# Recurrence layer: the output projection in another order, two more slots for h, and the statistics moved behind the fractions

## The chip, the cores and the metric

The kernel runs as one program on the 8 NeuronCores of one Trainium2 chip; each core computes its own 4 of the 32 images. The metric is the device time in microseconds (us) of the slowest core. Engines are named PE (TensorE), DVE (VectorE), ACT (ScalarE), POOL (GpSimd) and SP (the queue that issues most DMAs).

## What is computed

Four layers run one after another on x (32 images, 192 channels, 64x64 pixels, float32), each as `x = x + layer(group_norm(x))`. Layers 1 and 3 are Fourier layers, layer 0 is a convolution. The change is in layer 2, the recurrence (RWKV's WKV scan, forward and backward over the 4096 pixels of an image):

```
k, v, r = xs @ Wk.T, xs @ Wv.T, xs @ Wr.T
x_bi = 0.5 * (wkv_scan(real_w, u, k, v) + flip(wkv_scan(real_w, u, flip(k), flip(v))))
h = sigmoid(r) * x_bi
h = (h - mean(h)) * rsqrt(var(h) + 1e-5) * ln_g + ln_b      # over the 192 channels
out = h @ Wo.T
```

## The kernel before

**Tiling.** A core's 4 images are 2 pairs. The 2 x 192 = 384 channel rows of a pair are 3 tiles of 128 partitions: tile 0 holds channels 0 to 127 of the first image, tile 1 (`MIDDLE`) the last 64 of the first and the first 64 of the second, tile 2 the other 128 of the second. The tokens are 8 chunks of 512.

**Recurrence.** A pair has 48 units, 16 for each tile: unit u is one chunk in one direction. Units 0 to 7 of a tile are first visits of its chunks (k and v must be projected too), units 8 to 15 second visits, where the two directions are joined. For unit v, PE projects k and v of unit v+2 (`keys_and_values`), then runs a step of the output stage (`final`), then `fractions(v)` (denominator and, on second visits, numerator, 2 or 4 products), then products of the gate. ACT makes the exponentials of unit v+1 (`exps`), and the inverse of the denominator as exp(-ln) (`invert`, L1503 and L1505). DVE runs the scans (`top_scan` L1751, `past_scan` L1783) and, one unit late, the division (`divide`: L1803 on first visits, L1799 on second), then `join` and `gating`. Each engine's order is the order of this code; semaphores join them.

**Slots.** A divided chunk stays in a slot of `h` until its second visit is done and ACT's queue has stored it (`store_h`, L1520). `SLOTS` is 9, and slots are taken in turn by `slot_of`; `divide` waits for the store of the slot's last user (`h_stored`). `ratio` has three buffers.

**Output stage.** It goes through 8 blocks of 512 tokens of a pair, in frames of 5 steps (`FRAME`). h of all three tiles comes back by DMA (`load_h`, L1396, two buffers `h_again`). PE takes the mean of h in step 1 and of its squares in step 2 (`statistic`, L1654 and L1656), ACT squares the mean in step 3 (L1546), DVE makes the variance (L1843, L1846), ACT its log and the exponentials that spread it (L1549, L1527, L1534). PE projects h with `wo` before the normalisation (`result`: L1612, L1614, L1616), and DVE scales, adds x and takes statistics (`final_result`: L1828, L1830, L1834) for one tile in each of the next frame's steps 0, 1 and 2. The three banks of `final_ps` go round: step 1 waits until DVE has read the first result of the block before, step 2 the second, the results the third.

**Where it lies.** Pair 0's output stage runs in steps 0 to 42 of pair 1's recurrence. Pair 1's begins at its own unit 44 (`EARLY`) and goes on alone after unit 47. SP first loads half of the next layer's input (3 MB, L1442) and then block by block: store the block's result (L1407), load h two blocks on, load x.

## Time and profile before

| | us |
|---|---|
| median of 3 runs (2618.92 to 2620.87) | 2620.43 |
| the profiled execution's own time | 2619.95 |
| its span on the slowest core, core 1 | 2618.2 |
| the recurrence layer in that span, about | 1440 to 2290 |
| DVE busy in the whole span | 2027.6 (77%) |
| PE busy in the whole span | 2169.2 (83%) |

The span runs from the first to the last instruction of a core; 1.75 us of the execution's time lie around it. Trace times count from the span's start. A float32 product of 512 columns is two records of PE.

### The profile page before, as it was taken

Reading aid. Unit: us, or ns where it says so; the run is one execution under the profiler, and the core shown is the slowest. Engines: PE = TensorE matmul, PEld = TensorE weight load, DVE = VectorE, ACT = ScalarE, POOL = GpSimd, SP = SyncE. Lnnn points to the kernel's source line nnn. Section 1 sums busy time; section 2 is a strip of 40 time slices with the busy share of each in tenths; the row PEclk is TensorE's granted clock in tenths of the full one; section 3 lists DMA queues with packets and bytes.
Section 4 is the critical chain, followed back from the end, with each engine's and each line's share of the span. In section 5 each row is a group of like instructions: output and inputs, shape, how many; then the busy total and the mean of one; then the engine's idle time right before and its main releaser. Section 6 shows DMA issues by size and latency. Waiting matters only on the chain. (4 is left out here: it accounts for less than half of the span.)

```text
span 2618.2 us, 64475 instructions; the slowest of 8 cores (2597.6 to 2618.2 us)
## 1 busy us (share of the span) xinstructions
PE 2169.2 (83%) x26828; PEld 1505.3 (57%) x26828; DVE 2027.6 (77%) x4439; ACT 1641.1 (63%) x2505; POOL 399.8 (15%) x915
## 2 busy tenths in 40 slices
PE   2899999999999999585675779888898977785765
PEld 2799999999999955275552332333332332275553
DVE  5899999999999546565665699999999996665554
ACT  4999999999999622143431476776767775434422
POOL 2444444444444200000000000000000000000000
PEclk9999999999999989897778799999999998987777
DMA  8777777777777523340255100103121216650235
GB/s 272 233 236 238 238 239 236 241 237 240 235 240 235 190 77 129 123 149 1 86 204 171 49 16 17 61 9 129 41 101 41 101 45 207 204 173 1 68 126 169
DMA packets 117314, 380.00 MB, mean 145 GB/s; under 512 B 10272, under 2 KB 23328, under 8 KB 114208
## 3 DMA queue, kind: packets, MB, share of 16 engines
q1 hardware_dynamic: 110112, 363.30, 42.0%
q10 hardware_dynamic: 6912, 12.59, 1.2%
q8 instruction: 212, 3.47, 0.6%
q14 instruction: 78, 0.64, 0.1%
HBM read 312.50 MB, written 63.36 MB: 144 GB/s over the span
## 5 line engine op out<-in xcount | busy, mean ns | idle before, releaser
L273 ACT ACTIVATE stat_patches<-stat_patches,stat_shift,stat_rstd 128x384 f32<-128x384 f32 x1024 | 635.3, 693 | 85.5 <-POOL stat_shift L259 85.3
L412 DVE BATCH_NORM_STATS2 stat_raw<-stat_patches 64x6 f32<-64x384 f32 x1024 | 489.7, 536 | 24.4 <-DMA stat_patches<-patches 24.3
L302 PE MATMUL stat_conv_ps<-stat_patches,held 128*64 128x64 f32 x12288 | 414.9, 225 | 7.1 <-ACT stat_patches L273 4.9
L302 PEld LDWEIGHTS stat_conv_ps<-stat_patches,held 128*64 128x64 f32 x12288 | 385.6, 139 | 12.2 <-ACT stat_patches L273 5.8
L319 PE MATMUL stat_gram_ps<-stat_y 128*128 128x129 f32 x2048 | 297.2, 288 | 0.0
L319 PEld LDWEIGHTS stat_gram_ps<-stat_y 128*128 128x128 f32 x2048 | 248.2, 191 | 17.5
L279 ACT ACTIVATE stat_y<-stat_conv_ps 128x384 f32<-128x384 f32 x256 | 217.8, 851 | 5.1 <-PE stat_conv_ps L302 5.1
L446 DVE COPY stat_y<-stat_conv_ps 128x384 f32<-128x384 f32 x256 | 210.8, 824 | 7.5 <-PE stat_conv_ps L302 7.4
L257 POOL TENSOR_TENSOR stat_rstd<-stat_var,stat_half 128x8 f32<-128x8 f32 x128 | 212.9, 1663 | 10.7
L1783 DVE TENSOR_TENSOR_SCAN wkv_past<-wkv_own,wkv_past,wkv_gap 128x512 f32<-128x512 f32 x168 | 214.5, 1277 | 0.0
L1685 PE MATMUL wkv_frac_ps<-wkv_past,wkv_past_diag 128*128 128x512 f32 x288 | 160.5, 640 | 62.3 <-DVE wkv_past L1783 62.2
L324 PE MATMUL stat_gram_ps<-stat_y 128*64 128x65 f32 x2048 | 173.9, 228 | 0.0
L323 PE MATMUL stat_gram_ps<-stat_y 128*64 128x64 f32 x2048 | 173.7, 228 | 0.0
L1008 PE MATMUL f_vec_ps<-f_planes,f_conv 64*64 64x256 f32 x768 | 87.7, 569 | 97.8 <-DVE f_again L1197 63.5
L323 PEld LDWEIGHTS stat_gram_ps<-stat_y 128*64 128x64 f32 x2048 | 138.4, 137 | 31.1
L1686 PE MATMUL wkv_frac_ps<-wkv_own,wkv_ident 128*128 128x512 f32 x288 | 151.9, 610 | 0.0
L1685 PEld LDWEIGHTS wkv_frac_ps<-wkv_past,wkv_past_diag 128*128 128x128 f32 x288 | 48.1, 193 | 161.4 <-DVE wkv_past L1783 124.8
L324 PEld LDWEIGHTS stat_gram_ps<-stat_y 128*64 128x64 f32 x2048 | 138.4, 137 | 0.0
L1491 ACT ACTIVATE wkv_own<-wkv_gap,wkv_col 128x512 f32<-128x512 f32 x96 | 69.2, 721 | 99.3 <-DVE wkv_gap L1757 98.4
L1751 DVE TENSOR_TENSOR_SCAN wkv_top<-wkv_col,wkv_top,wkv_kvg 128x512 f32<-128x512 f32 x96 | 123.3, 1285 | 6.8 <-ACT wkv_kvg L1481 6.5
L1503 ACT ACTIVATE wkv_ratio<-wkv_frac_ps 128x512 f32<-128x512 f32 x96 | 57.0, 594 | 106.1 <-PE wkv_frac_ps L1686 106.0
L74 POOL TENSOR_TENSOR f_gn_rstd<-f_gn_var,f_gn_half 128x3 f32<-128x3 f32 x4 | 3.4, 848 | 746.8 <-DVE f_gn_sq L87 746.8
(274 smaller groups left out, 4219.8 us busy)
## 6 DMA issues: line engine op xcount, KB each, us to landing
stat_patches<-patches SPq DMA_DIRECT2D x256, 768.0 KB, 4.7
f_again<-after SPq DMA_DIRECT2D x24, 768.0 KB, 5.6
held<-after SPq DMA_DIRECT2D x20, 768.0 KB, 7.9
after<-wkv_h ACTq DMA_DIRECT2D x48, 256.0 KB, 2.1
wkv_h_again<-after SPq DMA_DIRECT2D x16, 768.0 KB, 8.2
after<-f_again SPq DMA_DIRECT2D x12, 768.0 KB, 5.6
out<-f_again SPq DMA_DIRECT2D x12, 768.0 KB, 6.9
held<-L_toeplitz SPq DMA_DIRECT2D x1, 6144.0 KB, 25.0
```

The source lines that it names most:

```text
L257: pool.tensor_tensor(rstd[:, d % 2, :], var[:, :], half[:, :], ALU.pow).then_inc(scale_steps, 1)
L273: ins = act.activation(at, at, ACT.Relu, bias=shift[:, n // 2 % 2, k:k + 1], scale=rstd[:, n // 2 % 2, k:k + 1])
L279: act.activation(to, of, ACT.Copy).then_inc(read_act, 1)
L302: ins = pe.matmul(conv_ps[64 * image:64 * image + 64, b % BANKS, PATCHES * c:PATCHES * (c + 1)], toeplitz[:, CHUNK * (s % CHUNKS) + GROUP ...
L319: ins = pe.matmul(bank[:, 0:2 * B3 + 1], here[:, n, 0:2 * B3], here[:, n, B3:CH + 1], start=(n == 0), stop=(n == PATCHES - 1), skip_group_ ...
L323: pe.matmul(bank[0:64, CORNER:CORNER + B3], a, a, start=False, stop=(n == PATCHES - 1), skip_group_check=True)
L324: ins = pe.matmul(bank[64:128, CORNER:CORNER + B3 + 1], c, here[:, n, 2 * B3:CH + 1], start=False, stop=(n == PATCHES - 1), skip_group_che ...
L412: ins = dve.bn_stats(raw[:, s % 2, image * JOBS + g, :], patches[0:64, s % BUFFERS, image, GROUP * g:GROUP * (g + 1), :].rearrange("p c n ...
L446: dve.tensor_copy(to, of).then_inc(read_dve, 1)
L1685: pe.matmul(frac_ps[:, which, :], past_diag[:, t, :], past[:, d, which, :], start=True, stop=False)
L1686: pe.matmul(frac_ps[:, which, :], ident[:, :], own[:, u % 3, which, BODY[d]], start=False, stop=True)\
L1783: dve.tensor_tensor_scan(flip(d, past[:, d, which, :]), flip(d, own[:, u % 3, which, SHIFTED[d]]), flip(d, gap[:, u % 2, :]), past[:, d, w ...
```

## The change

It does five things.

1. `SLOTS` goes from 9 to 11, and `ratio` from three buffers to two.
2. In the output stage PE makes the results of tiles 0 and 2 together in step 3 (`ends`): one full product each into two banks, then the middle tile's two 64-row halves (rows 0 to 63 for tile 0, rows 64 to 127 for tile 2) one after the other into those banks. Before, tiles 0 and 2 each had a product of all 128 rows of the middle tile.
3. The middle tile's result comes last, in step 4 (`middle`). Before, the order was tile 0 (step 3), tile 1 (step 4), tile 2 (step 1 of the next frame). DVE's `final_result` follows the new order, `IN_TURN = (0, 2, 1)`.
4. `ends` waits between its first and second product for the mean to be squared (`squared`), `middle` for the variance (`var_ready`).
5. For the last pair's own output stage, PE's `final` stands behind `fractions` in the units 44 to 47, no longer ahead of it.

```
-    SLOTS = STEPS + 1
+    SLOTS = STEPS + 3
+    IN_TURN = (0, 2, 1)
...
-        ratio = sb("ratio", [P, 3, 2, T])
+        ratio = sb("ratio", [P, 2, 2, T])
...
             def invert(i, u):
-                below = ratio[:, u % 3, 0, :]
+                below = ratio[:, u % 2, 0, :]
                 act.wait_ge(frac_made, fractions_made(i, u, 0))
-                if u >= 3:
-                    act.wait_ge(folded, i * folds(UNITS) + folds(u - 3) + 1)
+                if u >= 2:
+                    act.wait_ge(folded, i * folds(UNITS) + folds(u - 2) + 1)
...
-            def result(i, b, t):
-                if t == 0:
-                    pe.wait_ge(out_ready, i * BLOCKS + b * TILES)
-                elif t == 1:
-                    pe.wait_ge(squared, i * 2 * STEPS + 2 * b + 2)
-                else:
-                    pe.wait_ge(var_ready, i * 2 * STEPS + 2 * b + 1)
-                channels(final_bank(i, b, 2 + t), wo, t, lambda s: h_again[:, b % 2, s, :]).then_inc(out_made, 1)
+            def ends(i, b):
+
+                pe.wait_ge(out_ready, i * BLOCKS + b * TILES)
+                pe.matmul(final_bank(i, b, 2), wo[:, BLOCK[0, 0], :], h_again[:, b % 2, 0, :], start=True, stop=False)
+                pe.wait_ge(squared, i * 2 * STEPS + 2 * b + 2)
+                pe.matmul(final_bank(i, b, 3), wo[:, BLOCK[2, 2], :], h_again[:, b % 2, 2, :], start=True, stop=False)
+                for n, t, half in ((2, 0, slice(0, 64)), (3, 2, slice(64, 128))):
+                    pe.matmul(final_bank(i, b, n), wo[half, BLOCK[MIDDLE, t], :], h_again[half, b % 2, MIDDLE, :], start=False, stop=True)\
+                        .then_inc(out_made, 1)
+
+            def middle(i, b):
+
+                pe.wait_ge(var_ready, i * 2 * STEPS + 2 * b + 1)
+                channels(final_bank(i, b, 4), wo, MIDDLE, lambda s: h_again[:, b % 2, s, :]).then_inc(out_made, 1)
...
             def final(i, v):
                 b, f = divmod(v, FRAME)
-                if f == 1 and b > 0:
-                    result(i, b - 1, 2)
                 if b < STEPS:
                     if f in (1, 2):
                         statistic(i, b, f - 1)
-                    elif f in (3, 4):
-                        result(i, b, f - 3)
+                    elif f == 3:
+                        ends(i, b)
+                    elif f == 4:
+                        middle(i, b)
...
                     if before is not None and v < FINAL_UNITS:
                         final(before, v)
-                    if i == pairs - 1 and v >= EARLY:
-                        final(i, v - EARLY)
                     fractions(i, v)
                     for n in GATE_PRODUCTS.get(r, ()):
                         product(i, gate_job(t, n), wr, t, GATES[n])
+                    if i == pairs - 1 and v >= EARLY:
+                        final(i, v - EARLY)
...
-            def final_result(i, b, t):
-                m = b * TILES + t
+            def final_result(i, b, n):
+                m, t = b * TILES + n, IN_TURN[n]
...
-                bank = final_bank(i, b, 2 + t)
+                bank = final_bank(i, b, 2 + n)
```

First place, PE at the end of pair 1's recurrence, units 45 and 46, before: `wkv_ones` marks the statistics, `wkv_frac_ps` the fractions.

```order
L1654 MATMUL wkv_final_ps<-wkv_h_again,wkv_ones 128x512
L1656 MATMUL wkv_final_ps<-wkv_h_again,wkv_ones 64x512 x2
L1685 MATMUL wkv_frac_ps<-wkv_past,wkv_past_diag 128x512
L1686 MATMUL wkv_frac_ps<-wkv_own,wkv_ident 128x512
L1685 MATMUL wkv_frac_ps<-wkv_past,wkv_past_diag 128x512
L1686 MATMUL wkv_frac_ps<-wkv_own,wkv_ident 128x512
L1654 MATMUL wkv_final_ps<-wkv_squares,wkv_ones 128x512
L1656 MATMUL wkv_final_ps<-wkv_squares,wkv_ones 64x512 x2
```

The same place of PE in the changed kernel, from the fractions of unit 45 on:

```order
L1692 MATMUL wkv_frac_ps<-wkv_past,wkv_past_diag 128x512
L1693 MATMUL wkv_frac_ps<-wkv_own,wkv_ident 128x512
L1692 MATMUL wkv_frac_ps<-wkv_past,wkv_past_diag 128x512
L1693 MATMUL wkv_frac_ps<-wkv_own,wkv_ident 128x512
L1661 MATMUL wkv_final_ps<-wkv_h_again,wkv_ones 128x512
L1663 MATMUL wkv_final_ps<-wkv_h_again,wkv_ones 64x512 x2
```

The fractions of unit 45 stood behind the first statistic and now stand ahead of it; the same holds for units 46 and 47 and what follows.

Second place, DVE's divisions of units 16 to 19 of pair 1, which are the first four chunks of tile 1, with the semaphores that they wait for; before:

```order
L1803 TENSOR_TENSOR wkv_h<-wkv_ratio 128x512 [waits wkv_h_stored8,wkv_inverse]
...
L1803 TENSOR_TENSOR wkv_h<-wkv_ratio 128x512 [waits wkv_h_stored0,wkv_inverse]
...
L1803 TENSOR_TENSOR wkv_h<-wkv_ratio 128x512 [waits wkv_h_stored1,wkv_inverse]
...
L1803 TENSOR_TENSOR wkv_h<-wkv_ratio 128x512 [waits wkv_h_stored2,wkv_inverse]
```

And in the changed kernel:

```order
L1810 TENSOR_TENSOR wkv_h<-wkv_ratio 128x512 [waits wkv_h_stored8,wkv_inverse]
...
L1810 TENSOR_TENSOR wkv_h<-wkv_ratio 128x512 [waits wkv_h_stored9,wkv_inverse]
...
L1810 TENSOR_TENSOR wkv_h<-wkv_ratio 128x512 [waits wkv_h_stored10,wkv_inverse]
...
L1810 TENSOR_TENSOR wkv_h<-wkv_ratio 128x512 [waits wkv_h_stored0,wkv_inverse]
```

Slot 0, whose last user is the last chunk of tile 0 to be stored (unit 15), is wanted by unit 19 instead of unit 17.

Third place, PE in a frame of the output stage after the recurrence, before (one whole frame):

```order
L1654 MATMUL wkv_final_ps<-wkv_h_again,wkv_ones 128x512
L1656 MATMUL wkv_final_ps<-wkv_h_again,wkv_ones 64x512 x2
L1654 MATMUL wkv_final_ps<-wkv_squares,wkv_ones 128x512
L1656 MATMUL wkv_final_ps<-wkv_squares,wkv_ones 64x512 x2
L1612 MATMUL wkv_final_ps<-wkv_h_again,wkv_wo 128x512
L1614 MATMUL wkv_final_ps<-wkv_h_again,wkv_wo 128x512
L1612 MATMUL wkv_final_ps<-wkv_h_again,wkv_wo 128x512
L1616 MATMUL wkv_final_ps<-wkv_h_again,wkv_wo 64x512 x2
L1612 MATMUL wkv_final_ps<-wkv_h_again,wkv_wo 128x512
L1614 MATMUL wkv_final_ps<-wkv_h_again,wkv_wo 128x512
```

And in the changed kernel:

```order
L1661 MATMUL wkv_final_ps<-wkv_h_again,wkv_ones 128x512
L1663 MATMUL wkv_final_ps<-wkv_h_again,wkv_ones 64x512 x2
L1661 MATMUL wkv_final_ps<-wkv_squares,wkv_ones 128x512
L1663 MATMUL wkv_final_ps<-wkv_squares,wkv_ones 64x512 x2
L1637 MATMUL wkv_final_ps<-wkv_h_again,wkv_wo 128x512
L1639 MATMUL wkv_final_ps<-wkv_h_again,wkv_wo 128x512
L1641 MATMUL wkv_final_ps<-wkv_h_again,wkv_wo 128x512 x2
L1613 MATMUL wkv_final_ps<-wkv_h_again,wkv_wo 128x512
L1617 MATMUL wkv_final_ps<-wkv_h_again,wkv_wo 64x512 x2
```

Two full products over the middle tile (both L1614) became two products of 64 rows each (L1641), and the two end tiles now come ahead of the middle one.

## Rows read from the trace of the kernel before

**Rows 1.** The slowest core: span and mean granted TensorE clock.

```profile
core 1: 2618.2 us, clock 0.921
```

**Rows 2.** Busy time by stretch: pair 0, pair 1, its end.

```profile
core 1: us, PE busy (x) PEld busy (x) DVE busy (x) ACT busy (x) POOL busy (x), PEclk, DMA share, GB/s
1480.00:1800.00 320.00, 269.85 (x627) 101.16 (x625) 314.00 (x462) 228.12 (x374) 0.85 (x1) 0.97 0.13 46
1800.00:2160.00 360.00, 322.90 (x791) 117.41 (x792) 347.72 (x510) 259.60 (x418) 0.00 (x0) 1.00 0.17 61
2160.00:2200.00 40.00, 26.72 (x60) 8.96 (x58) 28.36 (x41) 20.70 (x32) 0.00 (x0) 0.87 0.54 191
```

**Rows 3.** DVE's waits for a slot: total, times, longest; the longest in the timeline.

```profile
DVE wkv_h L1803 <- DMA after<-wkv_h: 5.2, 2, 4.6
...
1954.43 0.69 DVE L1803 TENSOR_TENSOR wkv_h<-wkv_ratio 128x512 f32<-128x512 f32 x1 [4.62 <-DMA after<-wkv_h]
```

**Rows 4.** Timeline behind that wait, unit 19 (start, us, idle before it).

```profile
1961.98 1.12 PE L1685 MATMUL wkv_frac_ps<-wkv_past,wkv_past_diag 128*128 128x512 f32 x2 [1.40 <-DVE wkv_past L1783]
...
1964.68 0.63 ACT L1505 ACTIVATE wkv_ratio<-wkv_ratio 128x512 f32<-128x512 f32 x1
...
1968.17 0.66 DVE L1803 TENSOR_TENSOR wkv_h<-wkv_ratio 128x512 f32<-128x512 f32 x1
```

**Rows 5.** Timeline at the end of pair 1's recurrence.

```profile
2176.21 2.07 PE L1654 MATMUL wkv_final_ps<-wkv_h_again,wkv_ones 128*128 128x512 f32 x2 [10.28 <-DMA wkv_h_again<-after]
...
2179.71 1.13 PE L1685 MATMUL wkv_frac_ps<-wkv_past,wkv_past_diag 128*128 128x512 f32 x2
...
2183.52 0.69 DVE L1799 TENSOR_TENSOR wkv_ratio<-wkv_frac_ps,wkv_ratio 128x512 f32<-128x512 f32 x1 [7.71 <-PE wkv_frac_ps L1686]
...
2184.42 1.12 PE L1654 MATMUL wkv_final_ps<-wkv_squares,wkv_ones 128*128 128x512 f32 x2 [1.01 <-ACT wkv_squares L1541]
...
2186.48 1.12 PE L1685 MATMUL wkv_frac_ps<-wkv_past,wkv_past_diag 128*128 128x512 f32 x2
...
2190.02 1.02 PE L1612 MATMUL wkv_final_ps<-wkv_h_again,wkv_wo 128*128 128x512 f32 x2
...
2191.74 1.02 PE L1685 MATMUL wkv_frac_ps<-wkv_past,wkv_past_diag 128*128 128x512 f32 x2
...
2193.65 0.60 ACT L1503 ACTIVATE wkv_ratio<-wkv_frac_ps 128x512 f32<-128x512 f32 x1 [3.89 <-PE wkv_frac_ps L1686]
```

**Rows 6.** Timeline, one frame of the output stage alone.

```profile
2218.97 1.12 PE L1612 MATMUL wkv_final_ps<-wkv_h_again,wkv_wo 128*128 128x512 f32 x2
...
2219.09 0.60 ACT L1546 ACTIVATE wkv_spread<-wkv_final_ps 128x512 f32<-128x512 f32 x1 [4.43 <-PE wkv_final_ps L1656]
...
2220.79 1.02 PE L1612 MATMUL wkv_final_ps<-wkv_h_again,wkv_wo 128*128 128x512 f32 x2
...
2222.75 1.12 PE L1612 MATMUL wkv_final_ps<-wkv_h_again,wkv_wo 128*128 128x512 f32 x2
...
2222.87 0.70 DVE L1828 TENSOR_TENSOR wkv_final_ps<-wkv_final_ps,wkv_spread 128x512 f32<-128x512 f32 x1 [2.00 <-PE wkv_final_ps L1616]
...
2225.71 0.75 DVE L1830 SCALAR_TENSOR_TENSOR wkv_kvg<-wkv_final_ps,wkv_col,wkv_kvg 128x512 f32<-128x512 f32 x1
...
2226.61 1.10 PE L1654 MATMUL wkv_final_ps<-wkv_squares,wkv_ones 128*128 128x512 f32 x2
...
2228.76 0.60 ACT L1546 ACTIVATE wkv_spread<-wkv_final_ps 128x512 f32<-128x512 f32 x1 [2.60 <-PE wkv_final_ps L1656]
```

**Rows 7.** Products of 64 rows in pairs, and of 128 rows, 128 columns each.

```profile
1207.75 5.75 PE L950 MATMUL f_vec_ps<-f_spatial,f_spatial_in 128*128 128x128 f32 x50
...
1242.33 1.95 PE L906 MATMUL f_vec_ps<-f_trans,f_half_way 64*128 64x128 f32 x32
```

**Rows 8.** PE in two stretches: length, busy, granted clock, DMA share, GB/s.

```profile
2184.00:2213.00 29.00, 24.87 (x62) 1.00 0.35 107
...
2238.00:2244.00 6.00, 5.71 (x8) 0.50 1.00 322
```

More of the change, by code:

```diff
@@ L1788, in fractions @@
                 dve.wait_ge(sums, i * 4 * UNITS + 4 * u + 4)
-                dve.scalar_tensor_tensor(out=ratio[:, u % 3, 1, :], in0=past[:, d, 1, :], scalar=col[:, PAST, t:t + 1],
+                dve.scalar_tensor_tensor(out=ratio[:, u % 2, 1, :], in0=past[:, d, 1, :], scalar=col[:, PAST, t:t + 1],
                                          in1=own[:, u % 3, 1, BODY[d]], op0=ALU.mult, op1=ALU.add).then_inc(fraction, 1)
@@ L1794, in divide @@
                 slot, used, uses = slot_of(t, c)
-                over = ratio[:, u % 3, 1, :]
+                over = ratio[:, u % 2, 1, :]
                 if second(u):
@@ L1798, in divide @@
                     dve.wait_ge(frac_made, fractions_made(i, u, 1))
-                    dve.tensor_tensor(over, frac_ps[:, 1, :], ratio[:, u % 3, 0, :], ALU.mult).then_inc(folded, 1)
+                    dve.tensor_tensor(over, frac_ps[:, 1, :], ratio[:, u % 2, 0, :], ALU.mult).then_inc(folded, 1)
                     return
@@ L1802, in divide @@
                 dve.wait_ge(h_stored[slot], (i * uses + used) * 16)
-                dve.tensor_tensor(h[:, slot, :], over, ratio[:, u % 3, 0, :], ALU.mult).then_inc(folded, 1)
+                dve.tensor_tensor(h[:, slot, :], over, ratio[:, u % 2, 0, :], ALU.mult).then_inc(folded, 1)
             def join(i, u):
@@ L1809, in join @@
                     dve.wait_ge(folded, i * folds(UNITS) + folds(u) + 1)
-                    dve.tensor_tensor(chunk, chunk, ratio[:, u % 3, 1, :], ALU.add).then_inc(folded, 1)
+                    dve.tensor_tensor(chunk, chunk, ratio[:, u % 2, 1, :], ALU.add).then_inc(folded, 1)
             def gating(i, u):
```

2 lines of the change are left out of this document (1 added, 1 removed).

## The prediction

> **What bounds the kernel now.** I read the spans first, to know which core sets the time: core 1, 2618.2 us [rows 1]. All cores run the same code, so its layer is read in stretches. In the recurrence DVE is the bound: it is busy 314.0 of 320 us with pair 0 and 347.7 of 360 us with pair 1, where PE has 322.9 and ACT 259.6 [rows 2]. What shortens PE's work there gains nothing by itself; only what DVE waits for counts. At the end, 2160 to 2200, DVE is busy for 28.4 of 40 us only [rows 2], so a wait sets the pace. I then went through DVE's waits. Two of them carry the argument.
>
> The first is a division that waits for its slot: DVE stands 4.62 us at 1954.43, behind the store of the slot's last user, and such waits come to 5.2 us in 2 times, so the other, in pair 0, is 0.6 [rows 3]. The second is at the end of the recurrence: DVE stands 7.71 us before 2183.52 for the fractions of unit 45 [rows 5]. PE is not slow there: it stands 10.28 us for h of the output stage's first block, which lands at 2176.2, and unit 45's fractions are queued behind that statistic [rows 5].
>
> Behind unit 47 the output stage runs alone, and there I looked for the loop that closes. From ACT's square of the mean at 2219.09 over variance, log and two half exponentials DVE comes to its first scaling at 2222.87; its second result ends at 2225.71 + 0.75 = 2226.46; that frees the bank for the second statistic at 2226.61, whose end releases the next square at 2228.76 [rows 6]. That is 9.67 us a frame, and PE's results (from 2218.97 on) are not a link of it. They only just fit: PE's ten products fill the frame.
>
> **The change, part by part.**
>
> *Two more slots.* Unit 17 of pair 1 takes slot 9 instead of slot 0, and slot 0 is wanted two units later, some 13 us: pair 0's 48 units take 320 us, 6.7 each [rows 2]. The wait ended 4.62 us late, so it is gone in both pairs: -4.6 and -0.6, -5.2 in all. What is late next? Unit 19's division at 1968.17 would come at 1963.55. Its inverse ends today at 1964.68 + 0.63 = 1965.31, but 1.40 us of that is PE's own wait for DVE's scan, so it could end at 1963.9 [rows 4]: DVE would wait 0.4 us. In the changed kernel PE comes to this unit earlier: step 1 of the frame, three units ahead, loses the result of tile 2 (1.82 us for two full products [rows 6]), and step 3 grows by the third slot of `ends`, about 0.96 us; net 0.9 earlier, which covers the 0.4. Bounds: 5.2 if all of it is kept, 4.2 if the 0.4 comes back and the wait in pair 0 is filled by another. I take 5.2.
>
> *Two `ratio` buffers.* The inverse of unit u now waits for the division of u-2. DVE divides u-2 ahead of the first scan of u, and PE needs that scan for the denominator which the inverse reads; so the wait is always over: nothing. DVE's own writes stand in order behind its reads: nothing.
>
> *The end tiles together.* Two full products take 1.82 us, a full one with two halves side by side 1.96 us [rows 6], so a product takes about 0.86 and a change between full and split array about 0.1. Whether halves by rows run side by side, as halves by columns do, no row of this layer shows. The Fourier layer's do: 32 records of 64 rows take 1.95 us, 0.061 each, against 5.75 us for 50 records of 128 rows, 0.115 each [rows 7]. So the two 64-row products take one product's time, and `ends` costs 3 x 0.86 + 0.2 = 2.8 us against 3.6 before; at worst, one after the other, 3.6. In the recurrence DVE's 97% hides this; in the frames alone the loop above does. So a saving of 0.7 us in each of 16 frames, 11 us of PE's time, is worth nothing by itself. If that cover were gone, it would be worth at most 7 x 0.7 = 5 us in the last seven frames. In the units with step 3 the fractions stand up to 1 us later; the divisions there come long enough after their inverse (2.9 us at unit 19 [rows 4]).
>
> The Trainium skill, TensorEngine Tiling (Array Packing), Key Properties, says that a change of the tiling mode drains the engine. The frame has one such change more than before, and the rows make it 0.1 us; were a drain far dearer here, PE would become a link of the 9.67 us loop, and the page gives a reason to look at exactly that.
>
> *The order and the waits of `ends` and `middle`.* DVE's second result is now tile 2, whose spread ACT makes ahead of the middle tile's; its third is the middle tile. Neither is late in the frames alone: DVE runs its three results back to back from 2222.87. `ends` waits for the squared mean, which PE reaches 0.86 us after its start; in the frames alone ACT starts it 0.12 us after PE and takes 0.60 [rows 6], so it is there. Banks are freed in the same order. The loads of h and x are issued behind DVE's third result, as before. Nothing, then, for the 9.67 us loop.
>
> *The last output stage behind the fractions.* This is the large one. h of block 0 still lands at 2176.2. Today, from there to ACT's logarithm of unit 47 at 2193.65, PE does: statistic 3.5 us (2176.21 to 2179.71), fractions of unit 45 and a wait for the squares 4.7 us (to 2184.42), second statistic 2.06 (to 2186.48), fractions of unit 46 3.54 (to 2190.02), the first result 1.72 (to 2191.74), and half the fractions of unit 47 1.91 [rows 5]: 17.44 us. In the changed kernel unit 45's fractions are made while the load is under way, ACT has the squares ready behind unit 46's fractions, and the first result stands behind unit 47's. What is left is 3.5 + 3.54 + 2.06 + 1.91 = 11.0 us. So ACT's logarithm comes at 2187.2, and everything behind it, the chain of the frames alone, comes 17.4 - 11.0 = 6.4 us earlier, less about 0.1 for a semaphore more. DVE keeps up, since it gets its 7.71 us back. Bounds: if the exponentials of unit 47, which now stand behind ACT's wait for block 0's h, hold DVE up, the first result's 1.7 us is lost again and 4.6 stay; if PE, now idle for about 3 us and not 10.28, keeps its full clock, the first statistic takes 2.0 and not 3.5 us, and it is 7.8. I take 6.3.
>
> **The sum.** -5.2 - 6.3 = -11.5 us, against the profiled execution's 2619.95 (span 2618.2 and 1.75 around it) 2608.5, and against the median, 0.5 above it, 2608.9. I say 2609. The bounds, -4.2 - 4.6 = -8.8 and -5.2 - 7.8 = -13.0, give 2607.4 to 2611.6.
>
> **The rivals.**
>
> *Only the end gains.* DVE loses elsewhere what the slot gave: PE has 322.9 us for 360 in pair 1 [rows 2], and the margin behind the wait is down to a few tenths [rows 4]. For it: that margin. Against it: the next frame steps have more room than they need, and a lost 0.4 doesn't repeat. It gives -6.3: 2614.
>
> *Only the slots gain.* What the end gives is given back where the frames wait for their loads: each load of h is issued behind the results of the block two ahead. For it: the traffic is dense, with a DMA share of 1.00 from 2238 to 2244 [rows 8]. Against it: the loads follow the results, so they come earlier too. It gives -5.2: 2615.
>
> *The 64-row products run one after the other.* Then the change doesn't do what it says, and PE has no less to do. For it: no row of this layer. Against it: rows 7. As PE's results are no link of the loop, it costs at most the 0.4 at unit 19 and some tenths in the frames: 2610.
>
> *Slower: the clock falls in the frames alone.* PE gets 0.7 us or more of idle time in each frame. Behind a wait its records show 0.50 of full speed, 1.2 of 2.4 GHz, where a full frame has 1.00 [rows 8]. At half speed the frame's remaining 9.0 us of PE work take 17.9 instead of the loop's 9.67: +8.2 us a frame, and from 1.4 such frames on it eats the 11.5 us. Two of them give -11.5 + 16.4: 2625. Against it: between 2184 and 2213 PE is idle for 4.1 of 29 us at 1.00 [rows 8]. One more statistic of 2.0 us at half speed costs just 2 us.
>
> The Trainium skill, TensorE: Matmul & The Clock Gate, What's actually happening, holds that the slow clock is the default and activity lifts it, which is how such a fall would come about; the rows above show both levels.
>
> **How the numbers follow.** Forecast 0.55; only the end 0.13; only the slots 0.10; one after the other 0.07; the clock 0.05; and 0.10 for a gain above 13 us, when the full clock and the smaller waits of DVE come together. The likeliest gives 2609. For 8 in 10 the range goes up to the two half gains, 2615, and down to 2604. About 0.2% (5.2 us) is what a measurement of this kernel can tell from no change; the edge lies at 2615.2, so the half gains fall around it: faster 0.84, same 0.11, slower 0.05.
>
> **What would show each step.** Right: no wait of DVE for a store of h in the units 16 to 18; no long wait of DVE for unit 45's fractions, with PE's wait for the load behind them; from the landing of block 0's h to the logarithm of unit 47 about 11 us; frames without a load wait still 9.67 us, with PE idle for 0.7 us ahead of the first statistic; the two 64-row products in about 0.9 us. Wrong: frames that differ from 9.67, a clock at 0.50 in more stretches of the frames, or new waits of DVE for the inverse in units 16 to 22.

## The result and the profile after

The changed kernel takes 2612.36 us (median of 7 runs, against 2620.43 of before beside it); the ratio over comparable runs is 0.9964 [0.9951, 0.9976], that is -9.4 us (-6.3 to -12.8). The forecast was -11.5, 2609. (In some executions, whatever the kernel, one die runs slower; ratios leave these out, medians don't.) The profiled execution took 2608.61 us; the slowest core in it is now core 4:

```profile
core 1: 2600.8 us, clock 0.921
core 4: 2606.8 us, clock 0.921
```

Cores differ by 16 us and change places from run to run, so I compare core 1 with core 1 for places, and medians over all 8 cores for lengths. The lengths are taken between starts of DVE's divisions and scalings: the layer from the first division of pair 0 to the last scaling of the last block, the frames alone from block 0's first scaling to that last one. The 2.1 us between unit 47's division and block 0's first scaling stand in no column but the layer's.

| us, median of 8 cores | pair 0 | pair 1, units 0 to 44 | units 44 to 47 | frames alone | layer |
|---|---|---|---|---|---|
| before | 329.4 | 353.3 | 27.9 | 83.7 | 796.4 |
| changed | 327.2 | 351.6 | 18.9 | 85.1 | 786.3 |

The gain lies at the end of the recurrence, 9.0 us; only 1.7 came out of the 44 units that two more slots were to shorten. (Medians don't add up exactly.) Pair 0 lies between 327.2 and 329.3 us in all kernels below; four of them have the same pair 0 (e4_slots_behind, e8, e10 and e12) and spread over 2 us, so I read nothing from it.

**The same stretches as [rows 2]**, core 1 of the changed kernel:

```profile
core 1: us, PE busy (x) PEld busy (x) DVE busy (x) ACT busy (x) POOL busy (x), PEclk, DMA share, GB/s
1480.00:1800.00 320.00, 268.48 (x625) 100.21 (x623) 314.86 (x464) 229.89 (x374) 0.85 (x1) 0.97 0.13 46
1800.00:2160.00 360.00, 323.59 (x793) 114.26 (x794) 348.75 (x511) 259.99 (x421) 0.00 (x0) 0.99 0.18 61
2160.00:2200.00 40.00, 34.02 (x84) 11.04 (x82) 34.61 (x52) 25.46 (x38) 0.00 (x0) 0.96 0.67 237
```

In the last stretch DVE has 34.6 us to do instead of 28.4 and PE 34.0 instead of 26.7, at a clock of 0.96 instead of 0.87: work has moved into the hole. In pair 1 DVE gained one microsecond only.

**DVE's waits** between 1480 and 2170 (total, times, longest), to be held against [rows 3]:

```profile
DVE wkv_top L1758 <- ACT wkv_kvg L1482: 4.5, 8, 1.5
DVE wkv_ratio L1806 <- PE wkv_frac_ps L1693: 2.1, 1, 2.1
DVE wkv_own L1781 <- ACT wkv_gap L1497: 1.5, 3, 1.1
DVE wkv_h L1810 <- ACT wkv_ratio L1506: 1.1, 2, 0.9
```

No line names a store of h any more: the 5.2 us are gone. The waits for k and v (L1482) were there before, 3.6 us in 6 times, and have grown; the ones for the inverse (L1506) are new, and so is the one of 2.1 us for unit 14's fractions (L1806; 0.4 us on the seven other cores), of which more below. The divisions of units 16 to 20 (L1810) and the scan ahead of the last of them:

```profile
1942.08 0.67 DVE L1810 TENSOR_TENSOR wkv_h<-wkv_ratio 128x512 f32<-128x512 f32 x1
1950.46 0.67 DVE L1810 TENSOR_TENSOR wkv_h<-wkv_ratio 128x512 f32<-128x512 f32 x1
1957.85 0.67 DVE L1810 TENSOR_TENSOR wkv_h<-wkv_ratio 128x512 f32<-128x512 f32 x1
1965.15 0.69 DVE L1810 TENSOR_TENSOR wkv_h<-wkv_ratio 128x512 f32<-128x512 f32 x1 [0.89 <-ACT wkv_ratio L1506]
1970.77 1.29 DVE L1758 TENSOR_TENSOR_SCAN wkv_top<-wkv_col,wkv_top,wkv_kvg 128x512 f32<-128x512 f32 x1 [0.69 <-ACT wkv_kvg L1482]
1974.35 0.67 DVE L1810 TENSOR_TENSOR wkv_h<-wkv_ratio 128x512 f32<-128x512 f32 x1
```

Unit 17 comes 8.38 us behind unit 16, where it came 13.08 behind before (1954.43 in [rows 3], less 1941.35); that is the whole 4.7. But unit 19 now takes 7.30 and not 6.33 (1968.17 in [rows 4], less 1961.84), and unit 20 takes 9.20 and not 8.44.

**The end of pair 1's recurrence**, held against [rows 5]:

```profile
2172.74 1.12 PE L1661 MATMUL wkv_final_ps<-wkv_h_again,wkv_ones 128*128 128x512 f32 x2 [0.99 <-DMA wkv_h_again<-after]
...
2174.80 1.13 PE L1692 MATMUL wkv_frac_ps<-wkv_past,wkv_past_diag 128*128 128x512 f32 x2
...
2178.34 1.02 PE L1661 MATMUL wkv_final_ps<-wkv_squares,wkv_ones 128*128 128x512 f32 x2
...
2180.30 1.13 PE L1692 MATMUL wkv_frac_ps<-wkv_past,wkv_past_diag 128*128 128x512 f32 x2
...
2182.32 0.60 ACT L1504 ACTIVATE wkv_ratio<-wkv_frac_ps 128x512 f32<-128x512 f32 x1 [4.24 <-PE wkv_frac_ps L1693]
```

PE waits 0.99 us for h where it waited 10.28, since it makes unit 45's fractions meanwhile. From the landing to ACT's logarithm of unit 47 it is 2182.32 - 2172.74 = 9.6 us (17.44 before, 11.0 forecast): statistic 2.06, fractions 3.54, statistic 1.96, half the fractions 2.02. Against the forecast the first statistic is the difference, 2.06 instead of 3.5, as PE kept its full clock. Core 4, the slowest, had not kept it:

```profile
2171.78 2.02 PE L1661 MATMUL wkv_final_ps<-wkv_h_again,wkv_ones 128*128 128x512 f32 x2 [2.77 <-DMA wkv_h_again<-after]
...
2175.54 0.69 DVE L1781 TENSOR_TENSOR wkv_own<-wkv_own,wkv_kvg 128x512 f32<-128x512 f32 x1 [3.15 <-ACT wkv_gap L1497]
...
2183.01 0.60 ACT L1504 ACTIVATE wkv_ratio<-wkv_frac_ps 128x512 f32<-128x512 f32 x1 [4.24 <-PE wkv_frac_ps L1693]
```

Behind 2.77 us of waiting the same two records take 2.02 us instead of 1.12, and the chain 11.2 us. Here DVE also waits 3.15 us for the exponentials of unit 47, which stand behind ACT's own wait for h. This is the wait that the prediction made its lower bound of, but it costs nothing: PE goes through the chain without a gap. Units 44 to 47 take 24 us on this core and on core 3, and not 18 to 20, since h lands there 9.7 and 10.4 us behind DVE's division of unit 44, where it is 5.5 to 7.3 us on the six others, and since the chain runs partly at half clock.

**The same chain on all cores.** From PE's first statistic to ACT's logarithm of unit 47 it takes 17.4 to 18.9 us before, 18.6 in the median, and core 1 with its 17.44 is the shortest of the eight: on the others PE stays longer at half clock. The longest, core 5 of before:

```profile
2169.55 2.08 PE L1654 MATMUL wkv_final_ps<-wkv_h_again,wkv_ones 128*128 128x512 f32 x2 [9.13 <-DMA wkv_h_again<-after]
...
2173.46 2.08 PE L1685 MATMUL wkv_frac_ps<-wkv_past,wkv_past_diag 128*128 128x512 f32 x2
...
2188.43 0.60 ACT L1503 ACTIVATE wkv_ratio<-wkv_frac_ps 128x512 f32<-128x512 f32 x1 [3.89 <-PE wkv_frac_ps L1686]
```

In the changed kernel it takes 9.6 us on six cores and 11.1 and 11.2 on the two others, 9.6 in the median. The medians differ by 9.0 us, the whole gain of units 44 to 47; the landing of h, seen from unit 44's division, moved by 0.3 us only.

**The frames alone**, held against [rows 6]:

```profile
2183.49 0.58 ACT L1547 ACTIVATE wkv_spread<-wkv_final_ps 128x512 f32<-128x512 f32 x1
2183.84 1.02 PE L1637 MATMUL wkv_final_ps<-wkv_h_again,wkv_wo 128*128 128x512 f32 x2
...
2185.65 1.13 PE L1641 MATMUL wkv_final_ps<-wkv_h_again,wkv_wo 64*128 64x512 f32 x4
...
2186.71 1.12 PE L1613 MATMUL wkv_final_ps<-wkv_h_again,wkv_wo 128*128 128x512 f32 x2
...
2193.16 0.60 ACT L1547 ACTIVATE wkv_spread<-wkv_final_ps 128x512 f32<-128x512 f32 x1 [2.60 <-PE wkv_final_ps L1663]
...
2201.45 2.08 PE L1661 MATMUL wkv_final_ps<-wkv_h_again,wkv_ones 128*128 128x512 f32 x2 [3.30 <-DMA wkv_h_again<-after]
```

From square to square it is 2193.16 - 2183.49 = 9.67 us, the loop of [rows 6]. The end tiles take 2186.71 - 2183.84 = 2.87 us (forecast 2.8), the two 64-row products from 2185.65 on 1.06 of it. What makes a frame longer than 9.67 is in the last row: PE waits for the load of h, and here comes back at half clock.

The Trainium skill, TensorEngine Tiling (Array Packing), Key Properties, says that a change of the tiling mode drains the engine. The trace agrees, at a small price: three products of 0.86 are 2.58, so the changes of mode make up at most 0.29 of the 2.87 us.

### The profile page after: what moved, and what is told of

Same layout as the page of the kernel before. It is cut to its first block and busy times, and to the rows that moved or that the text cites. A ratio compares the mean times of both kernels' runs of the same rounds, so it can differ in the third digit from the quotient of the medians.

```text
span 2606.8 us, 64477 instructions; the slowest of 8 cores (2590.5 to 2606.8 us)
## 1 busy us (share of the span) xinstructions
PE 2162.2 (83%) x26828; PEld 1493.2 (57%) x26828; DVE 2029.1 (78%) x4439; ACT 1641.0 (63%) x2505; POOL 401.5 (15%) x915
## 5 line engine op out<-in xcount | busy, mean ns | idle before, releaser
L273 ACT ACTIVATE stat_patches<-stat_patches,stat_shift,stat_rstd 128x384 f32<-128x384 f32 x1024 | 635.3, 692 | 85.7 <-POOL stat_shift L259 85.7
L319 PEld LDWEIGHTS stat_gram_ps<-stat_y 128*128 128x128 f32 x2048 | 247.9, 191 | 17.4
```

The lines of the kernel that those rows point to most:

```text
L273: ins = act.activation(at, at, ACT.Relu, bias=shift[:, n // 2 % 2, k:k + 1], scale=rstd[:, n // 2 % 2, k:k + 1])
L319: ins = pe.matmul(bank[:, 0:2 * B3 + 1], here[:, n, 0:2 * B3], here[:, n, B3:CH + 1], start=(n == 0), stop=(n == PATCHES - 1), skip_group_ ...
```

## The theories and the experiments

Three things were to be explained: why 4.7 us at unit 17 became 1.7, why the end gave 9.0 and not 6.3, and what bounds the frames. My theory for the first was that the end tiles cost time in the recurrence, where PE has tile 0's and tile 2's products in step 3 and the middle tile's in step 4, 2.87 + 1.96 = 4.8 us in successive steps where it had 1.82 + 1.96 = 3.8, and nothing for the 1.82 us taken out of step 1. The rival was that the slots' gain is given back by itself, since DVE, coming earlier, finds PE and ACT not ready. The measured numbers of all runs:

| kernel | pair 1, units 0 to 44 | 44 to 47 | frames | layer | steps of units 4, 5, 14, 17, 19, 20 | ratio to before, timed |
|---|---|---|---|---|---|---|
| before | 353.3 | 27.9 | 83.7 | 796.4 | 6.33 8.44 6.80 13.07 6.33 8.44 | |
| changed | 351.6 | 18.9 | 85.1 | 786.3 | 6.91 8.84 7.32 8.38 7.30 9.19 | 0.9964 [0.9951, 0.9976] |
| e1_slots | 350.1 | 29.1 | 81.5 | 790.0 | 6.33 8.44 6.80 8.38 6.71 9.19 | 0.9983 [0.9969, 0.9997] |
| e2_behind | 353.1 | 18.9 | 83.8 | 786.2 | 6.33 8.44 6.80 12.71 6.33 8.44 | two runs only |
| e3_ends_behind | 355.5 | 19.0 | 84.9 | 791.5 | 6.92 8.84 9.63 11.72 6.33 8.44 | 1.0005 [0.9984, 1.0026] |
| e4_slots_behind | 349.9 | 18.7 | 81.2 | 780.9 | 6.33 8.44 6.81 8.38 6.71 9.19 | 0.9956 [0.9942, 0.9970] |
| e5_full_rows | 354.1 | 18.9 | 85.0 | 787.4 | 7.22 8.84 7.79 8.38 7.76 9.19 | 0.9966 [0.9952, 0.9979] |
| e7_ends3_middle1 | 353.4 | 19.1 | 84.9 | 787.7 | 6.58 8.44 7.56 8.41 6.88 8.44 | 0.9966 [0.9949, 0.9983] |
| e8_load_first | 350.1 | 20.1 | 74.6 | 773.7 | as e4_slots_behind | 0.9927 [0.9898, 0.9955] |
| e9_ends_load_first | 351.3 | 21.4 | 75.8 | 778.4 | as changed | 0.9915 [0.9894, 0.9935] |
| e10_h_before_held | 350.1 | 17.7 | 73.9 | 771.6 | | 0.9927 [0.9897, 0.9956] |
| e11_changed_again | 351.8 | 19.9 | 80.8 | 786.1 | | 0.9969 [0.9958, 0.9980] |
| e12_slots_behind_again | 350.0 | 23.4 | 85.7 | 788.9 | | 0.9957 [0.9943, 0.9970] |

Lengths are medians over the 8 cores of one profiled execution. The stretch of units 0 to 44 repeats to 0.2 us (changed 351.6 and 351.8; the same kernel without end tiles 349.9 and 350.0), the others don't: the frames of the one kernel behind e4 and e12 took 81.2 and 85.7. A change is therefore read from the first column where it lies there, and a single layer length is worth some 5 us either way.

### e1_slots: the two slots alone

```
-    SLOTS = STEPS + 1
+    SLOTS = STEPS + 3
...
-        ratio = sb("ratio", [P, 3, 2, T])
+        ratio = sb("ratio", [P, 2, 2, T])
```

> The kernel before with 11 slots and two ratio buffers, and nothing else of the change. Theory A (the slot wait is a real gain, and what is missing in the changed kernel was taken by the end tiles' step): unit 17's step is 4.4 to 5.1 us shorter on every core, the steps of units 4, 5 and 14 are those of before, those of 19 and 20 grow by 0.5 us at most together, and pair 1 from unit 0 to unit 44 is 4 to 5 us shorter; time 2616. Rival B (the shorter wait itself exposes PE's lateness): units 19 and 20 grow by 1.7 us as in the changed kernel, and the stretch is 3 us shorter; time 2617.5.

Units 0 to 44 fell by 3.2 us, 353.3 to 350.1. Unit 17 takes 8.38, 4.7 less; unit 19 gives back 0.38 and unit 20 0.75 with no end tiles in the program. So part of the loss is the slots' own: 1.1 us, between the 0.5 that theory A allowed and the 1.7 of rival B. A third unit takes back some too: unit 25, where DVE waits for ACT's spread, takes 10.8 us instead of 9.95 on seven of the eight cores here, and on three to five in the other kernels with 11 slots and the old projection (before: on one). Ratio 0.9983, -4.5 us [-0.8, -8.1]: inside it lies the forecast 5.2 as well as the 3.2 of the trace, so the columns decide.

### e2_behind: the last output stage behind the fractions, alone

```
-                    if i == pairs - 1 and v >= EARLY:
-                        final(i, v - EARLY)
                     fractions(i, v)
                     for n in GATE_PRODUCTS.get(r, ()):
                         product(i, gate_job(t, n), wr, t, GATES[n])
+                    if i == pairs - 1 and v >= EARLY:
+                        final(i, v - EARLY)
```

> The kernel before with the last pair's output step behind the fractions, and nothing else. Theory A (PE's order at the end is the larger part of the gain): units 44 to 47 take 18 to 24 us instead of 26 to 31 on every core, and the rest of the recurrence is that of before; time 2612. Rival B (the frames behind give it back at their load waits): the same units are shorter, but the seven frames grow by as much; time 2618 to 2620.

The 44 to 47 column falls from 27.9 to 18.9, as much as in the changed kernel, and the rest stands (353.1, 83.8). So all of the 9.0 us comes from this one part, and neither slots nor end tiles have a share in it. Only two runs could be compared, 2604.98 and 2608.86 us; that gives no ratio.

### e4_slots_behind: both, with the old output projection

The edits of e1_slots and of e2_behind together.

> The changed kernel without its end tiles: 11 slots and the output step behind the fractions, but the results of one tile each in the steps 3, 4 and 1 as before, with full products. Theory A (the end tiles together in step 3 cost DVE 2 to 3 us in pair 1): pair 1 from unit 0 to 44 is 2 to 3 us shorter than in the changed kernel, and the time is 2 to 3 us below it, 2608. Rival B (the end tiles are worth their 11 us of PE time somewhere): the time is above that of the changed kernel.

The two add up: 349.9 and 18.7. Its ratio, 0.9956, is as good as the changed kernel's or better, without the end tiles. Against the changed kernel it shows their price in the recurrence: 351.6 - 349.9 = 1.7 us more with them, a little under the 2 to 3 of theory A.

### e3_ends_behind: the end tiles without the slots

```
-    SLOTS = STEPS + 3
+    SLOTS = STEPS + 1
...
-        ratio = sb("ratio", [P, 2, 2, T])
+        ratio = sb("ratio", [P, 3, 2, T])
```

(against the changed kernel). The end tiles can't be tried with the last output stage ahead of the fractions: `ends` waits for the squared mean, in step 3 of frame 0, which is unit 47; ACT makes that square behind the inverse of unit 47, whose fractions would stand behind `ends` on PE. Each would wait for the other. This is read from the code; it wasn't run. Part 5 of the change is thus what makes part 2 possible.

> The changed kernel with 9 slots and three ratio buffers as before (end tiles together, middle tile last, output step behind the fractions). Theory A (the end tiles' step costs time in the recurrence): units 4, 5 and 14 are longer by 0.6, 0.4 and 0.5 us as in the changed kernel, unit 17 waits for its slot again, and the time is 1.5 us above that of the kernel with the output step behind the fractions alone. Rival B (the end tiles' step costs nothing): no more than 0.3 us apart from that kernel.

355.5 against 353.1 of e2_behind: the end tiles cost 2.4 us in the 44 units, in units 4 and 5 (+0.6, +0.4) and most in unit 14 (+2.8, against 0.5 expected); unit 17, with its slot wait, gives 1.0 back. What delays unit 14 is the wait of `ends` in unit 13. This is it in the changed kernel, core 1:

```profile
1902.26 1.28 ACT L1514 ACT_TABLE_LOAD   x1
1903.55 1.09 ACT L1514 ACTIVATE wkv_kvg<-wkv_job_ps 128x512 f32<-128x512 f32 x2
1904.66 1.28 ACT L1515 ACT_TABLE_LOAD   x1
1905.95 0.60 ACT L1547 ACTIVATE wkv_spread<-wkv_final_ps 128x512 f32<-128x512 f32 x1
...
1906.60 1.12 PE L1639 MATMUL wkv_final_ps<-wkv_h_again,wkv_wo 128*128 128x512 f32 x2 [2.91 <-ACT wkv_spread L1547]
...
1907.66 1.93 PE L1641 MATMUL wkv_final_ps<-wkv_h_again,wkv_wo 64*128 64x512 f32 x4
...
1909.52 1.98 PE L1692 MATMUL wkv_frac_ps<-wkv_past,wkv_past_diag 128*128 128x512 f32 x2
...
1923.81 0.69 DVE L1806 TENSOR_TENSOR wkv_ratio<-wkv_frac_ps,wkv_ratio 128x512 f32<-128x512 f32 x1 [2.10 <-PE wkv_frac_ps L1693]
```

PE stands 2.91 us between the first and the second product, until ACT has squared the mean (1905.95). Ahead of that square stand unit 12's two sigmoids of the gate, between two loads of ACT's tables of 1.28 us each; only this frame of the eight meets them, and in no other does the second product wait. The wait is 2.9 us on all eight cores. On core 1 PE then runs at half clock for a while (granted 0.50 from 1907.95 to 1911.20): 1.93 and 1.98 us for what takes 1.13 and 1.12 elsewhere. All that is queued behind, the fractions first, is late, and one unit on, DVE waits 2.10 us for them. The seven other cores keep the full clock behind the same wait; core 3:

```profile
1904.07 1.12 PE L1639 MATMUL wkv_final_ps<-wkv_h_again,wkv_wo 128*128 128x512 f32 x2 [2.87 <-ACT wkv_spread L1547]
...
1905.12 1.13 PE L1641 MATMUL wkv_final_ps<-wkv_h_again,wkv_wo 64*128 64x512 f32 x4
...
1919.62 0.69 DVE L1806 TENSOR_TENSOR wkv_ratio<-wkv_frac_ps,wkv_ratio 128x512 f32<-128x512 f32 x1 [0.41 <-PE wkv_frac_ps L1693]
```

So unit 14 takes 9.0 us on core 1 and 7.3 on the others, against 6.8 before: 2.2 us with the half clock, 0.5 without it. In e3_ends_behind seven cores of eight fell to half clock there (9.0 to 9.6 us), and one did not (7.3): that is the +2.8. In e11_changed_again it was two of eight. What decides whether the clock falls stays open. The old order has a wait here as well, but for DVE's scan and of 1.05 us, with the clock kept (e4_slots_behind, core 1):

```profile
1905.65 1.12 PE L1685 MATMUL wkv_frac_ps<-wkv_past,wkv_past_diag 128*128 128x512 f32 x2 [1.05 <-DVE wkv_past L1783]
...
1960.95 0.69 DVE L1803 TENSOR_TENSOR wkv_h<-wkv_ratio 128x512 f32<-128x512 f32 x1 [0.30 <-ACT wkv_ratio L1505]
```

Behind its wait PE has no gap in either kernel until unit 20, for some 60 us. What is added to it there is not hidden by anything: unit 19's division, last row, waits 0.30 us for the inverse here and 0.89 in the changed kernel.

### e5_full_rows: the middle tile's halves as products of 128 rows

```
-                for n, t, half in ((2, 0, slice(0, 64)), (3, 2, slice(64, 128))):
-                    pe.matmul(final_bank(i, b, n), wo[half, BLOCK[MIDDLE, t], :], h_again[half, b % 2, MIDDLE, :], start=False, stop=True)\
+                for n, t in ((2, 0), (3, 2)):
+                    pe.matmul(final_bank(i, b, n), wo[:, BLOCK[MIDDLE, t], :], h_again[:, b % 2, MIDDLE, :], start=False, stop=True)\
```

> The changed kernel with full 128-row products over the middle tile for both end tiles, one after the other, in place of the two 64-row halves. Theory A (the halves run side by side and save 0.8 us of PE's time in a frame; that saving is idle time in the frames alone, and idle time lets the clock fall): the end tiles' step takes 3.6 us of PE and not 2.85; in the recurrence units 4, 5, 19 and 20 of pair 1 lose another 0.5 to 1.5 us together; the seven frames alone are no longer than in the changed kernel, 83 to 85.5 us. Rival B (the halves don't save): all steps as in the changed kernel within 0.3 us.

The four records (L1641) at the same place, core 1, in the changed kernel and, below it, in this one:

```profile
1829.27 1.13 PE L1641 MATMUL wkv_final_ps<-wkv_h_again,wkv_wo 64*128 64x512 f32 x4
```

```profile
1829.26 1.88 PE L1641 MATMUL wkv_final_ps<-wkv_h_again,wkv_wo 128*128 128x512 f32 x4
```

1.13 against 1.88 us: the two halves by rows run side by side, and it saves 0.75 us, 0.7 forecast. It shows in units 4, 14 and 19 (7.22, 7.79 and 7.76 against 6.91, 7.32 and 7.30) and in the stretch, 354.1 against 351.6. So PE's time in step 3 is not hidden: of the 0.75 us, some 0.46 reach DVE in each of five frames of the eight (units 3 and 4 together, 14, 19, 25 and 29), 2.3 of the 2.5 us. In the frames alone, by the same edit, nothing changed (85.0, 85.1), as the forecast's loop has it.

### e7_ends3_middle1: the middle tile in step 1 of the next frame

```
             def final(i, v):
                 b, f = divmod(v, FRAME)
+                if f == 1 and b > 0:
+                    middle(i, b - 1)
...
                     elif f == 3:
                         ends(i, b)
-                    elif f == 4:
-                        middle(i, b)
```

> The changed kernel with the middle tile's product moved from step 4 to step 1 of the next frame, where tile 2's stood before. Theory A (what DVE loses behind unit 3 and unit 18 comes from PE having 4.8 us of results in two successive units instead of 3.8): units 4 and 5 are back within 0.3 us of the kernel before (6.33 and 8.44), units 19 and 20 at 6.7 and 9.2, and pair 1 from unit 0 to 44 takes 350 to 350.5 us. Unit 14 keeps its 0.5, since it comes from the wait for the squared mean. Rival B (the loss comes with the longer step 3 alone): units 4 and 5 stay at 6.9 and 8.8.

If two successive heavy steps are the trouble, parting them should heal it. The units behind step 4 do come back: unit 5 to 8.44, unit 4 from 6.91 to 6.58 and unit 19 from 7.30 to 6.88. (Unit 20's 8.44 is no gain of it: e1_slots has 9.19 there without end tiles, and here unit 18 has lost 0.9 just ahead.) But the whole stretch takes 353.4, 1.8 more than the changed kernel: units 13, 16 and 18 lose 0.6, 0.5 and 0.9 us against it and units 27 to 29 together 2.1. The loss moved to other units. And behind the wait of `ends`, 2.8 us, all eight cores fell to half clock. That the two heavy steps cost units 4 and 5 their time is confirmed; that this placing would get it back is refuted.

### e8_load_first: the load of h ahead of the store

```
+                if b + 2 < STEPS:
+                    load_h(i, b + 2)
                 store_result(i, b)
                 if b + 2 < STEPS:
-                    load_h(i, b + 2)
                     load_x_again(i, b + 2)
```

on e4_slots_behind, in SP's traffic of the last output stage; the loads of x stay behind.

> The kernel with 11 slots and the output step behind the fractions, single results as before, and in the last pair's frames h of the block two ahead is loaded ahead of the store of the block's result: the load then waits for PE's products and not for DVE's third result, which ends about 4 us later. Theory A (the frames alone are set by the 9.67 us loop and by loads of h that come late, with the fallen clock behind them): the waits for h in the frames fall from 5.8 us in the mean to under 2, the mean clock there goes to 1.00, and the seven frames take 71 to 76 us instead of 81.4; time 2596. Rival B (the frames are bound by the DMA traffic itself): the frames stay at 79 to 82 us, since the same bytes pass.

SP's queue and two of PE's first statistics on core 3 (start, us):

```profile
2190.14 0.36 SPq L1396 DMA_DIRECT2D wkv_h_again<-after  x1
...
2193.92 0.36 SPq L1407 DMA_DIRECT2D after<-wkv_kvg  x1
...
2199.56 1.02 PE L1655 MATMUL wkv_final_ps<-wkv_h_again,wkv_ones 128*128 128x512 f32 x2
...
2209.23 1.02 PE L1655 MATMUL wkv_final_ps<-wkv_h_again,wkv_ones 128*128 128x512 f32 x2
```

The load is issued 3.8 us ahead of the store, no statistic waits for h, PE keeps 1.00, and from statistic to statistic it is 9.67 us. The frames fell from 81.2 us (85.7 in e12) to 74.6, where seven frames of 9.67 and the last scalings, 4.2, make 71.9. PE's waits for h in them went from 5.8 to 1.8 us a core and their mean clock from 0.978 to 0.995. So in e4, and by e9_ends_load_first below in the changed kernel, it is the load of h that bounds the frames: each wait costs its own length and, where the clock falls, what comes after it. In before the same waits are in the trace; it was not tried there. The ratio, 0.9927, is -19 us for all three edits together, beyond the changed kernel's -9.4; the intervals touch (0.9955 and 0.9951).

### e9_ends_load_first: the same on the changed kernel

> The changed kernel with the same earlier loads of h. Theory A (the changed kernel's longer frames, 85.5 against 81.4 us, come from its idle PE and the clock that falls behind load waits): with the waits gone its frames are within 1 us of those of the other kernel with earlier loads, and what is left between the two is the recurrence's 1.7 us. Rival B (the end tiles lengthen the frames themselves): the frames stay 2 us or more longer than there.

Frames 75.8, layer 778.4, ratio 0.9915, -22 us, with an interval clear of the changed kernel's. With the loads in time, PE has its ten products less 0.75 us in each frame, and frames still take 9.67, at least five of the seven on every core. The saving on PE is worth nothing there, as forecast, and the idle time it makes doesn't take the clock down by itself: 0.980 in these frames (0.995 in e8), and each core still has one or two longer waits for h (1.1 to 5.4 us). The frames are 1.2 us longer than e8's, just outside theory A's 1 us and inside rival B's 2. The intervals of e8 and e9 overlap; which projection is better there can't be told from them.

### e10_h_before_held: h also ahead of the next layer's input

On e8_load_first, the half of the next layer's input (3 MB, `held`) is issued behind the first two loads of h and x:

```
-                early = slice(0, TOKENS // 2)
-                sp.dma_start(xn[:, :, early], out_rows[0, :, :, early]).then_inc(handed_on, 16)
                 for b in range(2):
                     load_h(i, b)
                     load_x_again(i, b)
+                early = slice(0, TOKENS // 2)
+                sp.dma_start(xn[:, :, early], out_rows[0, :, :, early]).then_inc(handed_on, 16)
```

> The kernel with 11 slots, the output step behind the fractions and the earlier loads of h; and the 3 MB load for the next layer is issued behind the loads of the first two blocks, not ahead of them. Theory A (what is left of the end of the recurrence, 18 us on some cores and 24 on others, hangs on when h of the first block lands, since the first statistic stands ahead of unit 46's fractions and PE starts it at the fallen clock): the units 44 to 47 take 18 to 19 us on all 8 cores, and the slowest core gains up to 5 us; time 2596 to 2600. Rival B (the load isn't what splits the cores): some cores still take 24 us; time as with the earlier loads alone, 2604.

Core 1, PE's first statistic of block 0 and ACT's logarithm of unit 47:

```profile
2168.25 1.02 PE L1655 MATMUL wkv_final_ps<-wkv_h_again,wkv_ones 128*128 128x512 f32 x2
...
2177.73 0.60 ACT L1504 ACTIVATE wkv_ratio<-wkv_frac_ps 128x512 f32<-128x512 f32 x1 [4.24 <-PE wkv_frac_ps L1687]
```

The statistic waits for nothing, and units 44 to 47 take 17.4 to 17.7 us on all eight cores, where e8_load_first, which differs in this one edit, had 18.2 to 24.4 (the changed kernel 17.9 to 24.3). What scattered there was the landing of h behind 3 MB. Over e8's 0.9927 the ratio shows no gain: the runs that it uses have a median of 2596.9 us, against e8's 2603.6 from three; layer 771.6, the shortest.

### e11_changed_again and e12_slots_behind_again

The changed kernel and e4_slots_behind once more, side by side.

> The changed kernel once more, to stand on one chip beside the kernel that leaves out its end tiles. Both theories: 2609 to 2613, 7 to 10 us below the kernel before.

> 11 slots and the output step behind the fractions with single results, once more, beside the changed kernel on the same chip. Theory A (the end tiles cost 1.7 us in the recurrence and 2 to 3 us of fallen clock in the frames): 3 to 6 us below the changed kernel. Rival B (the difference of the first runs was the chip's): within 2 us of it.

0.9969 and 0.9957, 3 us apart, with intervals that overlap as before, while the layers lie 2.8 us apart the other way; neither theory A nor rival B is decided by it. The 1.8 us in units 0 to 44 came again (351.8 and 350.0); the difference of 4 us in the frames (85.1 against 81.2) did not, it came out the other way (80.8 and 85.7). I had begun to believe that the end tiles make the frames alone longer, too; that stays unshown. With the loads in their old place, the length of a core's frames goes with its clock, 77 to 81 us where it is 1.00 and 84 to 87 where it is 0.94, and both go with when its loads land.

## Why the prediction was right, and where it was not

**The time** came as forecast in its sign and size, -9.4 (ratio) or -10.1 (layer) for -11.5, but out of two errors that offset each other: the recurrence gave 3.5 us too little (1.7 of 5.2), the end 2.7 too much (9.0 of 6.3). That the total came so close is luck.

**Two more slots, -5.2: too large by 2.** The wait at unit 17 is gone to the full, 4.7. The question "what is late next?" was asked, the 0.4 us at unit 19 was found, and then dropped. It came (0.38), and 0.75 more at unit 20, which the prediction did not look at. What the slots alone give is 3.2 us in pair 1 (e1 against before, e4 against e2: 353.1 - 349.9 = 3.2). The bound of 4.2 was thus too narrow: it allowed for one late unit, where two are late on every core and a third, unit 25, on some. For pair 0 nothing can be told.

**The end tiles, 0: the failed step.** "In the recurrence DVE's 97% hides this" and "net 0.9 earlier, which covers the 0.4" were wrong. Set against DVE's divisions, PE's fractions in the changed kernel (core 1, less e4's) are 1.06 us late in unit 15 (4.67 later, where DVE is 3.61 later), 0.67 early in unit 16, which loses tile 2's products, 0.48 late in unit 18 and 0.60 in unit 19. So the relief of 1.7 us and the growth of 1.15 us in step 3 are there, net some 0.5 early where 0.9 was forecast; but PE came to unit 16 already 1.06 late, from the `ends` of unit 13 and its wait, and, without a gap, carried it along. This is the same on the seven cores that kept the clock: there too DVE waits for unit 14's fractions, if only 0.4 us, so the wait of `ends` is enough for it. The prediction summed over three units and took PE's start for unchanged. At units 4 and 5 there is no relief at all, since block 0 has no result ahead of it in step 1. And the square of the mean, "there" by the frames alone ([rows 6]), is 2.91 us away at unit 13, where ACT has the gate's sigmoids and two table loads to do first. Cost: 1.7 to 1.8 us with the slots; 2.4 without, where seven cores fell to half clock.

**Halves side by side: right.** 2.87 us for the three slots of `ends` (2.8), 0.75 saved by the halves (0.7; e5). **`ratio` in two buffers: nothing seen.** No division or inverse waits for it in e1, whose units 4, 5 and 14 take what they took before.

**Behind the fractions, -6.3: right in mechanism, too small.** The link of 17.44 us became 9.6 on core 1, 7.8 less, which was the upper bound, by the clock that PE kept; core 4 at half clock had 11.2 for the 11.0 forecast. The rest of the 9.0 comes from reading the old chain on core 1 alone, the slowest core but the one with the shortest chain: the median core had 18.6 us to lose from. DVE's wait for unit 47's exponentials, of which the lower bound of 4.6 was made, came on three cores (0.9 to 4.1 us) and cost nothing, as PE's chain had no gap there; the two cores with 24 us, one of which set the kernel's time, have a late h instead.

**The frames alone, 0: right for the loop** (9.67 before, after, in e8 and in e9), and right that PE's results are no link of it. But of the 56 frames of the 8 cores only 20 were that short in before and 26 in the changed kernel; the others took 9.8 to 16.9 us, with PE waiting for the load of h, which the forecast left as it was. The rival of a falling clock is half true: half clock does occur behind waits for h, before and after, but not by the 0.7 us of idle time alone (e9: 0.980). The Trainium skill, TensorE: Matmul & The Clock Gate, What's actually happening, says that activity lifts the clock from its slow default; the trace agrees, with 2.08 us for two records behind 3.30 us of waiting and 1.13 without, though not every such wait brings the fall (2.9 us at unit 13: one core of eight). The rival "only the end gains" is nearest to what happened: 9.0 of the 10.1 us lie there.

**Still open:** pair 0's 2 us, what ties the unit 25 of some cores to the slots, whether the end tiles cost anything in the frames alone, what decides whether the clock falls behind a wait of 2.9 us, and which projection is better with the loads in time. By the trace the old projection is 1.7 us shorter in the recurrence; in the whole time the two can't be told apart.

## What to carry to other kernels

A chain that crosses a half clock has another length on every core; read it on all of them, not on the slowest alone (17.44 us there, 18.6 in the median). A busy share over 360 us doesn't hide anything in a particular unit: find where the engine last waited, and count its work and its new waits from there on (here it ran some 60 us without a gap, on 90% overall). Where a new wait is put into an in-order queue, look up what the other engine has to do at each place where it will occur, not in the quiet stretch alone: seven frames of eight had the square in time, and the eighth had two table loads ahead of it. Where a stall is removed, follow what waits next for several units and not for one; here two of them took back 1.1 of 4.7 us, and a third up to 0.9 on some cores. And before the compute of a loop is shortened, look at what ends its waits: one load moved ahead of one store took 5 to 11 us off the frames (e8 against e4 and e12, e9 against the changed kernel and its second run), where the whole change gave 9.4.

## What the runs showed of the hardware

Two products of 64 rows and 512 columns on the two row halves took 1.13 us in their records, against 1.88 for two of 128 rows; to the next product it is 1.06 us, where one full product takes 0.86. A load of ACT's tables took 1.28 us.

The records ran at half clock behind waits of PE of 2.77, 2.91 and 3.30 us, and kept the full one behind 0.99, 1.05 and 1.40 us. But the length of the wait doesn't settle it: behind one and the same wait of 2.8 to 2.9 us the clock fell on one core of eight in the changed kernel, on seven in e3_ends_behind and on all eight in e7_ends3_middle1. Where it fell, in the first two, unit 14 took 1.7 to 2.3 us longer. Lengths in between occur too, where the clock changes within a product (e10_h_before_held, core 1):

```profile
2163.02 1.56 PE L1686 MATMUL wkv_frac_ps<-wkv_past,wkv_past_diag 128*128 128x512 f32 x2 [3.09 <-DVE wkv_past L1784]
```

1.56 us lies between 1.12 and 2.08; the granted clock is 1.00 from 2162.00 to 2163.50 and 0.50 from 2163.70 to 2166.90.
